# Attention scores of two blocks issued as one pair on the two 64-row halves of TensorE

### What is the reference?

```python
x = x + tanh(g_xattn[0]) * L0_xattn(layernorm(x), ctx, mask)   # 4 windows of 128, 8 heads of 8, softmax over 128
x = x + tanh(g_ffn[0])   * L0_ffn(layernorm(x))                # fp8-rounded 512x512 matmul
x = x + tanh(g_xattn[1]) * L1_xattn(layernorm(x), ctx)         # 32 heads of 16, 8 key heads, softmax over 128
x = x + tanh(g_ffn[1])   * L1_ffn(layernorm(x))                # 8 experts of rank 16
# attention in either layer: softmax(q k^T / sqrt(d)) v for 32 (window, head) or head maps of 128 x 128
```

### What was edited?

Blocks n and n+1 are issued together by `score_pair`: four matmuls of 64 rows and 256 columns instead of two of 128 rows and 512 columns, alternating between rows 0 to 63 into one bank and rows 64 to 127 into the next. The first layer's queries need no zeroed half any more. In the second layer the key heads are reordered so that the two halves of the rows hold heads 0 to 3 and 4 to 7; the weights of the output are reordered on the host to fit. The pair is issued after the values of an odd block.

```diff
-        xln0 = sb("xln0", [P, DM]); q0 = sb("q0", [P, GROUPS, DM]); k0 = sb("k0", [P, GH, DM])
+        xln0 = sb("xln0", [P, DM]); q0 = sb("q0", [P, DM]); k0 = sb("k0", [P, GH, DM])
-        k1b = sb("k1b", [P, KV, P])
+        k1b = sb("k1b", [P, BH, P])
-            def scores(n):
+            def score_pair(n):
                 b = n % BANKS
-                if n >= S_BANKS:
-                    pe.wait_ge(S["probs"], n - S_BANKS + 1)
-                out = SC[n % S_BANKS]
+                if n + 1 >= S_BANKS:
+                    pe.wait_ge(S["probs"], n - S_BANKS + 2)
                 if n < BANKS:
                     w = b // GROUPS
                     pe.wait_ge(S["k0"], w + 1)
-                    if n == 0:
-                        pe.wait_ge(S["q0_zero"], GROUPS)
-                    if b % GROUPS == 0:
-                        pe.wait_ge(S["q0_first"], w // 2 + 1)
-                    else:
-                        pe.wait_ge(S["q0_second"], w // 2 + 1)
+                    pe.wait_ge(S["q0_first"], w // 2 + 1)
+                    pe.wait_ge(S["q0_second"], w // 2 + 1)
                     at = slice(w * P, (w + 1) * P)
-                    last = mm(out[:, :].rearrange("p (h j) -> p h j", h=GH), q0[:, b % GROUPS, at],
-                              k0[:, :, at], start=True, stop=True)
+                    queries, keys = q0[:, at], k0[:, :, at]
                 else:
-                    rep, s = b // 2, b % 2
-                    pe.wait_ge(S["q1"], rep + 1)
+                    pe.wait_ge(S["q1"], b // 2 + 1)
                     if b == 0:
                         pe.wait_ge(S["k1b"], 1)
-                    last = mm(out[:, :], q1[:, rep, :],
-                              k1b[:, s * BH:(s + 1) * BH, :].rearrange("p h j -> p (h j)"), start=True, stop=True)
-                last.then_inc(S["scores"], 1)
+                    queries, keys = q1[:, b // 2, :], k1b[:, :, :]
+                for two in range(2):
+                    heads = slice(2 * two, 2 * two + 2)
+                    for g in range(2):
+                        rows = slice(g * GROUP_ROW, (g + 1) * GROUP_ROW)
+                        out = SC[(n + g) % S_BANKS][:, 2 * two * P:2 * (two + 1) * P]
+                        last = mm(out.rearrange("p (h j) -> p h j", h=2), queries[rows], keys[rows, heads],
+                                  start=True, stop=True)
+                        if two == 1:
+                            last.then_inc(S["scores"], 1)
...
             keys0_mm(1)
-            scores(0)
+            score_pair(0)
             queries0_mm(1)
-            scores(1)
-            scores(2)
...
+            score_pair(2)
-            for n in range(T_LAG, BANKS + T_LAG):
-                if n < BANKS:
-                    scores(n)
-                if n == BANKS + T_LAG - 1:
-                    last_transposes(n - T_LAG)
+            for n in range(BANKS):
+                if n == BANKS - 1:
+                    last_transposes(n)
                 else:
-                    transposes(n - T_LAG)
+                    transposes(n)
...
-                if n > T_LAG:
-                    values(n - T_LAG - 1)
+                if n > 0:
+                    values(n - 1)
+                if n % 2 == 1 and n + 3 < BANKS:
+                    score_pair(n + 3)
...
             q1_mm(1)
-            scores(BANKS)
-            scores(BANKS + 1)
+            score_pair(BANKS)
             q1_mm(2)
-            scores(BANKS + 2)
+            score_pair(BANKS + 2)
             q1_mm(3)
-            for n in range(BANKS + T_LAG, 2 * BANKS + T_LAG):
-                if n < 2 * BANKS:
-                    scores(n)
-                if n == 2 * BANKS - 1:
+            for n in range(BANKS, 2 * BANKS):
+                if n == 2 * BANKS - 4:
                     wo_mm(0)
...
-                    transposes(n - T_LAG)
-                if n > BANKS + T_LAG:
-                    values(n - T_LAG - 1)
-                if n == 2 * BANKS + 1:
+                    transposes(n)
+                if n > BANKS:
+                    values(n - 1)
+                if n % 2 == 1 and n + 3 < 2 * BANKS:
+                    score_pair(n + 3)
+                if n == 2 * BANKS - 2:
                     wo_mm(1)
...
-            dve.wait_ge(S["erow"], 1)
-            dve.memset(q0[GROUP_ROW:P, 0, :], 0.0).then_inc(S["q0_zero"], 1)
-            dve.memset(q0[0:GROUP_ROW, 1, :], 0.0).then_inc(S["q0_zero"], 1)
...
-            pool.tensor_tensor(k1b[:, :, :], k1[:, :].unsqueeze(1).to_broadcast([P, KV, P]),
-                               cst[:, KEYS:KEYS + KV].unsqueeze(2).to_broadcast([P, KV, P]), ALU.mult)\
+            pool.tensor_tensor(k1b[:, :, :], k1[:, :].unsqueeze(1).to_broadcast([P, BH, P]),
+                               cst[:, KEYS:KEYS + BH].unsqueeze(2).to_broadcast([P, BH, P]), ALU.mult)\
                 .then_inc(S["k1b"], 1)
```

More of the change, by code:

```diff
@@ L48 @@
 EXPONENT = 0x7F80
-BK, BQ, BV, BO, LNW, HEADS, KEYS, GX, GF, S_IN, S_W, S_OUT, BR = 0, 1, 2, 3, 4, 8, 12, 20, 22, 24, 25, 26, 27
+BK, BQ, BV, BO, LNW, HEADS, KEYS, GX, GF, S_IN, S_W, S_OUT, BR = 0, 1, 2, 3, 4, 8, 12, 16, 18, 20, 21, 22, 23
 NCST = BR + EXPERTS
@@ L105, in flamingo_block @@
         q1 = sb("q1", [P, REP, P])
-        rsb = sb("rsb", [P, P]); k1 = sb("k1", [P, P]); k1b = sb("k1b", [P, KV, P]); v1 = sb("v1", [P, KV, SLOT])
+        rsb = sb("rsb", [P, P]); k1 = sb("k1", [P, P]); k1b = sb("k1b", [P, BH, P]); v1 = sb("v1", [P, KV, SLOT])
         o1 = sb("o1", [P, REP, P]); x3 = sb("x3", [P, DM])
@@ L133, in flamingo_block @@
                                           "wq1", "wo1", "wlow", "wup")}
-        S = {n: sem(n) for n in """warm_set zeroed q0_zero wq1_mean wmean mud wlow_mean wlow_c rsb_mm rsb mrow bn mv ve rs rsi gain inv fac bqs identb erow
+        S = {n: sem(n) for n in """warm_set zeroed wq1_mean wmean mud wlow_mean wlow_c rsb_mm rsb mrow bn mv ve rs rsi gain inv fac bqs identb erow
              xln0 k0_mm q0_mm k0 q0_first q0_second v0_mm v0 kv1_mm k1 v1 k1b ws ws_pool wm_e wm ws_t ws_t_last wu wq8 wq1
@@ L314, in _ @@
             last.then_inc(S["v0_mm"], 1)
-            for n in range(T_LAG, BANKS + T_LAG):
-                if n < BANKS:
-                    scores(n)
-                if n == BANKS + T_LAG - 1:
-                    last_transposes(n - T_LAG)
-                else:
-                    transposes(n - T_LAG)
-                if n == BANKS:
+            score_pair(2)
+            for n in range(BANKS):
+                if n == BANKS - 1:
+                    last_transposes(n)
+                else:
+                    transposes(n)
+                if n == BANKS - T_LAG:
                     pe.wait_ge(LD["wkv1"], 16)
@@ L380, in _ @@
             q1_mm(1)
-            scores(BANKS)
-            scores(BANKS + 1)
+            score_pair(BANKS)
             q1_mm(2)
-            scores(BANKS + 2)
+            score_pair(BANKS + 2)
             q1_mm(3)
-            for n in range(BANKS + T_LAG, 2 * BANKS + T_LAG):
-                if n < 2 * BANKS:
-                    scores(n)
+            for n in range(BANKS, 2 * BANKS):
+                if n == 2 * BANKS - 4:
+                    wo_mm(0)
                 if n == 2 * BANKS - 1:
-                    wo_mm(0)
-                if n == 2 * BANKS + T_LAG - 1:
-                    last_transposes(n - T_LAG)
-                else:
-                    transposes(n - T_LAG)
-                if n > BANKS + T_LAG:
-                    values(n - T_LAG - 1)
-                if n == 2 * BANKS + 1:
+                    last_transposes(n)
+                else:
+                    transposes(n)
[4 more added lines that the diff above has]
+                if n == 2 * BANKS - 2:
                     wo_mm(1)
@@ L459, in _ @@
                 act.wait_ge(S["q0_mm"], h + 1)
-                act.activation(q0[rows, 0, h * HALF:(h + 1) * HALF], Q0P[h][rows, 0:HALF], ACT.Identity,
+                act.activation(q0[rows, h * HALF:(h + 1) * HALF], Q0P[h][rows, 0:HALF], ACT.Identity,
                                bias=bqs[rows, 0:1], scale=float(DH0) ** -0.5).then_inc(S["q0_first"], 1)
@@ L486, in _ @@
             act.activation(k1[:, :], KV1[:, 0:P], ACT.Copy, scale=float(DH1) ** -0.5).then_inc(S["k1"], 1)
-            vals = KV1[:, P:2 * P].rearrange("p (g s d) -> p s g d", s=2, d=DH1)
+            vals = KV1[:, P:2 * P].rearrange("p (s g d) -> p s g d", s=2, d=DH1)
             for s in range(2):
@@ L562, in queries0 @@
                 rows = slice(GROUP_ROW, P)
-                dve.tensor_scalar(q0[rows, 1, h * HALF:(h + 1) * HALF], Q0P[h][rows, 0:HALF], cst[rows, BQ:BQ + 1],
+                dve.tensor_scalar(q0[rows, h * HALF:(h + 1) * HALF], Q0P[h][rows, 0:HALF], cst[rows, BQ:BQ + 1],
                                   float(DH0) ** -0.5, ALU.add, ALU.mult).then_inc(S["q0_second"], 1)
@@ L939 @@
     for k in range(KV):
-        head = k % BH * 2 + k // BH
-        cst[head * DH1:(head + 1) * DH1, KEYS + k] = 1.0
```

(3 more changed lines are left out.)

### What did one profiled run look like?

The page is one execution under the profiler, slowest core; times in us unless marked ns, Lnnn a source line. Parts: engine busy times, 40 slices in busy tenths (PEclk is TensorE's granted clock), DMA queues, the critical chain, the costliest instruction groups (busy, mean ns, idle before and its releaser), DMA issues.

```text
span 82.7 us, 1313 instructions; the slowest of 8 cores (79.9 to 82.7 us)
## 1 busy us (share of the span) xinstructions
PE 70.0 (85%) x412; PEld 40.0 (48%) x412; DVE 56.7 (68%) x140; ACT 39.6 (48%) x165; POOL 32.6 (39%) x40
## 2 busy tenths in 40 slices
PE   5999992699999989997007998999999999898950
PEld 2325551255547657432005946867555455436630
DVE  4177790776898899969993698265687769335440
ACT  6000209998678979320003823149798981103200
POOL 6120007563756866899900002005568552002000
PEclk9999999956999999999996599999999999999996
DMA  0789999999100000000000000000000000000003
GB/s 20 143 160 301 309 339 380 358 318 307 64 8 0 4 0 0 0 0 0 0 0 0 8 0 0 0 0 0 0 0 0 0 0 8 0 0 0 0 0 127
DMA packets 2167, 5.90 MB, mean 71 GB/s; under 512 B 369, under 2 KB 881, under 8 KB 1778
## 3 DMA queue, kind: packets, MB, share of 16 engines
q1 hardware_dynamic: 2162, 5.84, 23.0%
HBM read 5.57 MB, written 0.26 MB: 71 GB/s over the span
## 4 chain that ended last, share of the span: by engine, by line
PE 55%; DVE 14%; DMA 12%; POOL 6%; ACT 4%; issue 2%; SPq 2%; DVEq 0%; POOLq 0%
DMA wf<-in_wf 12%; PE PT L221 9%; PE SC L208 9%; PE SC L201 6%; PE B L291 5%; PE O L256 4%; DVE ye L543 4%; DVE ya L538 3%; PE A L275 2%; SPq L154 2%; PE O L183 2%; PE B L275 2%; DVE wm L543 2%; PE PT L369 2%; PE SC L183 2%
## 5 line engine op out<-in xcount | busy, mean ns | idle before, releaser
L435 ACT ACTIVATE prob<-SC,nmax 128x128 f32<-128x128 f32 x64 | 22.5, 372 | 5.7 <-DVE nmax L595 5.7
L840 POOL TENSOR_TENSOR prob<-prob,prec 128x512 f32<-128x512 f32 x14 | 14.6, 1046 | 14.5 <-DVE prec L600 14.5
L595 DVE TENSOR_REDUCE nmax<-SC 128x4 f32<-128x512 f32 x16 | 11.0, 689 | 5.1 <-PE SC L208 3.1
L435 ACT ACTIVATION_READ_ACCUMULATOR prob<-SC,nmax 128x1 f32 x64 | 13.4, 210 | 0.0
L201 PE MATMUL SC<-k,q 128*128 128x512 f32 x16 | 9.4, 682 | 2.2 <-ACT prob L435 2.1
L221 PEld LDWEIGHTS PT<-w,prob 128*128 128x128 f32 x56 | 7.1, 149 | 7.2 <-issue 4.9
L606 DVE COPY probt<-PT 128x512 f32<-128x512 f32 x14 | 9.5, 677 | 1.2 <-PE PT L221 0.9
L835 POOL TENSOR_TENSOR rs<-ve,halfm 128x1 f32<-128x1 f32 x4 | 2.6, 661 | 18.7 <-DVE ve L535 18.7
L221 PE MATMUL PT<-w,prob 128*128 128x128 f32 x56 | 9.4, 295 | 0.2 <-POOL prob L840 0.2
L208 PE MATMUL SC<-k1b,q 128*128 128x512 f32 x16 | 8.3, 612 | 0.0
L183 PE MATMUL SC<-warm_src 128*128 128x512 bf16 x20 | 7.5, 541 | 0.9 <-POOL warm_src L864 0.9
(11 more groups left out here) (161 smaller groups left out, 117.4 us busy)
## 6 DMA issues: line engine op xcount, KB each, us to landing
wf<-in_wf SPq DMA_DIRECT2D x1, 1024.0 KB, 9.5
wq<-in_wq SPq DMA_DIRECT2D x1, 1024.0 KB, 12.5
wo<-in_wo SPq DMA_DIRECT2D x1, 1024.0 KB, 14.8
wkv<-in_wkv SPq DMA_DIRECT2D x1, 512.0 KB, 10.3
wlow<-in_wlow SPq DMA_DIRECT2D x1, 272.0 KB, 14.8
x<-in_x SPq DMA_DIRECT2D x1, 256.0 KB, 3.2
ctxn<-in_ctxn SPq DMA_DIRECT2D x1, 256.0 KB, 5.7
maskb<-in_mask SPq DMA_DIRECT2D x1, 256.0 KB, 9.7
```

The source lines that it names most:

```text
L435: last = act.activation(prob[:, n % P_BUFS, h, :], SC[n % S_BANKS][:, h * P:(h + 1) * P], ACT.Exp, bias=nmax[:, n, h:h + 1], accum_out=psu ...
L595: dve.tensor_reduce(nmax[:, n, :], SC[n % S_BANKS][:, :].rearrange("p (h j) -> p h j", h=BH), AX_X, ALU.max, negate=True).then_inc(S["nmax ...
L840: pool.tensor_tensor(at, at, prec[:, n, :].unsqueeze(2).to_broadcast([P, BH, P]), ALU.mult)\
```

### What were the times without the change?

| | before |
|---|---|
| time, median of 3 runs | 85.66 us (85.44 to 85.7) |
| profiled execution: span of the slowest core | 82.7 us (cores 79.9 to 82.7) |
| TensorE matmul busy | 70.0 us (85%) |
| VectorE busy | 56.7 us (68%) |
| ScalarE busy | 39.6 us (48%) |
| GpSimd busy | 32.6 us (39%) |
| mean granted TensorE clock of the slowest core | 0.951 |
| first layer's blocks on the chain of waits | about 13.6 to 29.8 us |
| second layer's blocks on the chain of waits | about 53.3 to 71.9 us |

### What was expected?

It took TensorE (1.85 us per block) as the pace, ScalarE close behind (1.51 us), with ScalarE then waiting for late pairs. Losses of 1.9 and 1.4 us in two layers gave +3.3 us: 88.9 us, range 86.9 to 91.2.

### What happened to the run time?

Run time went up by 11.4%.

The changed kernel takes 94.98 us (93.84 to 96.02) against 85.55 us before (84.28 to 85.7), 9.4 us more; the ratio is 1.114, 95% interval 1.102 to 1.126. That is slower, as forecast, but far outside the range of 86.9 to 91.2 us. In some executions of either kernel cores of one die show a lower clock and the time is some per cent longer, and every ratio given with an interval leaves those runs out.

A forecast was written before the change was run, and what follows sets the result against it.

The forecast's parts named there:

- this cause and its mechanism: Later pairs, queued behind one block more of transposes and values: ScalarE idles 1.8 us per pair against some 0.5 before.
- the two ways to the pair: Before a pair: VectorE's copy (0.68 us) and the values, or normalising on GpSimd (1.04 us) ahead of the transposes.
- the credit: Tail behind each layer's last exponentials: 1.2 us back, as TensorE and VectorE have caught up; less VectorE work-off in the second.
- 3.1 us of losses: Per layer: 2.6 us ScalarE idle time for two pairs, plus 0.5 us for the second pair's wait for a bank.
- 1.9 and 1.4: Net loss in us of the first and second layer after the shorter tail, both on the path to the end.
- Its reason: Granted clock: more idle TensorE could bring a lower one; no size given, only the range widened upwards.
- The other side: Waits hide and TensorE's saved microsecond per pair counts: some 0.3 us over twelve blocks, 82.0 us; faster by over 0.3%: 0.07.

### Why was the prediction right in its direction and wrong in its size?

The main cause of the 9.4 us is twofold: the pair of score blocks stands too late in TensorE's queue, some 6 us, and TensorE's granted clock falls to half, some 4 us. The split holds in this order of work only, as the two do not simply add: the late place alone, with full-array matmuls, gave a ratio to before of 1.078, half-array matmuls alone, in the order of before, 1.113, and both together 1.114.

**The place of the pair in TensorE's queue: some 6 us.** The changed order alone, with the full-array matmuls of before and nearly their clock, gave 91.46 us, ratio 1.078; the changed kernel with short bf16 filler matmuls in TensorE's idle stretches, which held its clock up, gave 90.05 us, ratio 1.072, which is 0.072 x 85.6 = 6.2 us. Putting the pair ahead of the odd block's transposes and of the values behind them, with filler, brought 85.58 us, against 85.15 us before in the same comparison. The forecast named this cause and its mechanism. It said that from the end of one block's exponentials to the next pair's first exponentials there would be 3.3 us, filled with 1.5 us of work, so 4.8 us from pair to pair; the filled kernel has its last two pairs at 64.39 and 69.05 us, 4.66 us apart. Of the two ways to the pair that it named, the changed kernel's chain of waits takes the one through normalising (1.05 us on GpSimd), not the one through VectorE's copy that it added up; both are about as long. It said that a pair would take 1.1 us instead of 2.1: it takes 1.06 to 1.18 us. That row tiles overlap is also in the Trainium skill, "TensorE: Matmul & The Clock Gate", section "Measured speedup vs the span model", with 3.07 times for four row tiles. The trace agrees for two halves, with 1.72 / 1.11 = 1.5 times.

What failed in this part is the credit: the forecast said that behind the last block of exponentials the tail shortens, 1.2 us in either layer, and took off some more in the second, so that 3.1 us of losses were entered as 1.9 and 1.4. The traces give almost nothing back. In the second layer it is 3.8 us before from the end of the last exponentials (68.05 us) to the end of the last value matmuls (71.86 us); in the filled kernel it is 3.5 us (73.78 to 77.31). In the first layer, up to the end of VectorE's last copy, it is 2.5 us before (27.33 to 29.80) and 2.3 us filled (28.99 to 31.31). So 0.2 and 0.3 us came back, not 1.2 and 1.7. The tail is not TensorE's queue: it is the last two blocks' own chain, as the filled kernel's chain of waits shows:

```profile
72.41 0.19 DVE prec L612
72.59 0.07 issue
72.66 1.05 POOL prob L849
73.71 0.04 issue
73.76 0.66 PE PT L222 x4
74.41 0.36 PE O L257 x8
74.77 1.05 PE B L292 x2
```

Reciprocal, normalising, transposes, values and an output matmul still follow the last exponentials. By stage, from the fourth score block or the second pair to the end of VectorE's last copy, the first layer takes 16.6 us filled (14.73 to 31.31), against 14.8 us in the slowest core before (15.04 to 29.80, with a dip of its clock) and 13.3 us in one without a dip (13.65 to 26.94). The second, from its first scores to its last values, takes 21.3 us (55.97 to 77.31) against 18.6 us (53.27 to 71.86). That is +3.3 us and +2.7 us against cores with a full clock, where the forecast had 1.9 and 1.4 and its losses without the credit 3.1 each. (Against the slowest core's own first layer, which its dip made longer, it is +1.8 us.) With the place alone and no fall of the clock the ratio of 1.072 stands for 91.7 us, already above the range's upper end of 91.2.

**The granted clock: some 4 us.** The forecast said in one sentence that more idle time of TensorE could lower the clock and only widened its range. It put no term in the sum, and that is the step by which it missed most. Filler matmuls in the idle stretches brought the ratio from 1.114 to 1.072: 0.042 x 85.6 = 3.6 us. In the slowest core the first layer takes 20.0 us from the second pair (15.54 to 35.57) against 16.6 us filled: three of its pairs take 1.98 to 2.13 us in place of 1.1. One pair of its second layer fell too, in this core of the eight alone. The time is that of the slowest core: its span is 93.0 us against 88.2 us filled, 4.8 us more, while the median of the eight cores is 89.4 against 87.2 us, 2.2 us more. Up to about 1 us of the 9.4 may be neither cause: in the profiled executions the 1 MB transfer ahead of the first exponentials was worked on 0.9 us later after the change than before, on average over the cores; no run tested that.

**Its reason was half right as well.** Idle time was not the whole of it. With the order of before and only the score matmuls cut to half of the array, TensorE was as busy as before (86% of the span, 85% before), and the kernel took 93.69 us, ratio 1.113: the clock stood at 0.50 for 17 to 20 us in every core, with no gap in TensorE's work from 18 to 30 us. With nine filler matmuls in the one idle stretch ahead of it the same kernel took 85.39 us, 0.3% above before by the medians and 2.1% by the lowest runs. With the changed order and full-array matmuls the clock fell in four of eight cores, around idle stretches of 1.48 to 2.73 us, and was back after 3.4 us; the changed kernel itself, with the same order and half-array pairs, fell in all eight, and the first fall lasted 6.8 to 13.7 us. So the large loss takes both: an idle stretch ahead of the fourth score block, and half-array matmuls behind it, with which the clock stays down longer. When a stretch brings a fall is open: in that kernel with full-array matmuls stretches of 1.66 and 1.70 us brought none.

**The other side** that the forecast named, 82.0 us by TensorE's saved time, did not come even with the pair earlier and the clock held up. There pairs are 3.45 us apart in place of 3.7 for two blocks, but the second pair waits for a bank, and the kernel is 0.5% above before by the medians and 2.3% by the lowest runs. That the saved microsecond per pair is worth little is shown; how the rest divides between the second pair's wait and the filler's own time was not tried.

### What carries over to other kernels?

When work is issued in larger units, look first at what stands ahead of the unit in the in-order queue, and at how long the next engine has to live on what it holds: here one block of exponentials (1.5 us) had to cover a chain of some 3.2 us (4.66 us from pair to pair, less that block), and that cost more than the overlap could save. A matmul on half of the array can be the same length and still cost 8 us through the clock, if an idle stretch comes ahead of it; look at the granted clock of every core in the kernel before, and if it dips anywhere near the change, price the change at half clock too. Do not credit a shorter tail unless the tail's own chain gets shorter.

### What did the runs show of the hardware that was not expected?

- At the half clock, score matmuls of 64 rows with 128-row transposes and values between them stayed at 1.2 GHz for 17 to 20 us on all eight cores, from 18 to 30 us without a gap; the same sequence entered at 2.4 GHz stayed at 2.4 GHz, in the second layer and, with filler, in the first (but for one core in one of four runs). With 128-row score matmuls every fall in the first layer lasted 3.4 us, in two cores before and in four with the place in the queue changed alone.
- Idle stretches of TensorE of 1.48 to 2.73 us came with such a fall in six cores of these two kernels, and stretches of 1.66 and 1.70 us in two others with none.
- Two 64-row matmul streams into two banks took 1.06 to 1.18 us where the same columns one after the other take 1.72 us, a gain of 1.5 to 1.6 and not of 2.
- Between the layers three bf16 roundings of VectorE took 0.69 us in seven cores of the changed kernel and 1.67 us in the eighth; in the filled one 0.68 us in four cores and 1.66 us in four. In the slowest core of the filled kernel, one of the slow four, the GpSimd addition beside them took 1.16 us in place of 1.34 us. What decides between the two was not tested.
